# Layer 0 attention: half-row maxima products, rotary turn by transfer, high and low parts on other engines

**Profile.** How to read it: one execution, slowest core, us unless ns; L and a number is a source line. 1 busy time by engine, 2 the same in 40 slices (tenths; PEclk the granted TensorE clock), 3 DMA queues, 4 the chain that set the end, 5 groups by cost and what they waited for, 6 DMA issues and landing times. The chain is left out here.

```text
span 2355.8 us, 30254 instructions
## 1 busy us (share of the span) xinstructions
PE 1857.3 (79%) x9058; PEld 893.1 (38%) x9058; DVE 1773.8 (75%) x3815; ACT 1002.6 (43%) x1963; POOL 866.3 (37%) x707
## 2 busy tenths in 40 slices
PE   4989889889555699659996955998556888829997
PEld 2434334333244233422324422334511333427775
DVE  4788888887555687359974667883368999869998
ACT  1334333333242367126991102663155666425553
POOL 3566666666403022130001021221104666534443
PEclk8999999999777799678997977997686988859998
DMA  2000000000001311051100004110011000020000
GB/s 88 3 5 6 3 5 5 3 5 3 28 1 45 108 43 29 12 173 29 42 22 2 1 29 134 43 43 3 19 28 27 0 0 0 0 91 1 0 0 18
DMA packets 71123, 64.53 MB, mean 27 GB/s; under 512 B 20978, under 2 KB 65524, under 8 KB 70356
## 3 DMA queue, kind: packets, MB, share of 16 engines
q1 hardware_dynamic: 70996, 63.00, 8.8%
HBM read 37.27 MB, written 19.92 MB: 24 GB/s over the span
## 5 line engine op out<-in xcount | busy, mean ns | idle before, releaser
L2188 ACT ACTIVATE l0a_core_probs<-bank 128x512 f32<-128x512 f32 x256 | 152.0, 597 | 325.2 <-PE bank L2101 319.3
L538 PE MATMUL bank<-stg_k_st,stg_q_st 48*128 48x512 bf16 (+3 forms) x768 | 171.8, 348 | 53.5 <-PEq L266 48.5
L1503 POOL TENSOR_TENSOR l3scan_hc<-l3scan_state,l3scan_c_sb 128x512 f32<-128x512 f32 x128 | 162.1, 1269 | 81.9 <-DVE l3scan_state L1485 73.2
L554 PE MATMUL bank<-stg_q_st,stg_k_st 64*128 64x512 bf16 (+3 forms) x768 | 166.2, 335 | 24.8 <-ACT l1a_core_probs L610 7.9
L2028 DVE TENSOR_REDUCE l0a_core_rowmax<-bank 128x1 f32<-128x512 f32 x256 | 168.8, 664 | 18.9 <-PE bank L2008 17.3
L1443 PE MATMUL bank<-l3scan_hc,ident 128*128 128x512 f32 x256 | 152.7, 687 | 30.1 <-DVE l3m_zs L1495 21.0
L591 DVE TENSOR_REDUCE l1f_core_rowmax<-bank 128x1 f32<-128x512 f32 x256 | 154.4, 670 | 10.2 <-PE bank L538 10.1
L2218 POOL TENSOR_TENSOR l0a_core_total<-l0a_core_total,l0a_core_probs 128x1024 f32<-128x1024 f32 x64 | 155.1, 2423 | 8.6 <-ACT l0a_core_probs L2188 1.6
L610 ACT ACTIVATE l1f_core_probs<-bank 128x512 f32<-128x512 f32 x256 | 138.0, 602 | 44.7 <-PE bank L554 41.4
L2008 PE MATMUL bank<-l0a_core_k_hi,l0a_core_q_split 128*128 128x512 f32 x256 | 150.2, 595 | 8.1 <-DVE l0a_core_rowmax L2028 5.1
L1485 DVE TENSOR_TENSOR_SCAN l3scan_state<-l3scan_decay,bank 128x512 f32<-128x512 f32 x128 | 153.9, 1207 | 1.5 <-ACT l3scan_decay L1465 1.5
(11 more groups left out here) (498 smaller groups left out, 4308.5 us busy)
## 6 DMA issues: line engine op xcount, KB each, us to landing
l3g_w<-in_l3f_w SPq DMA_DIRECT2D x18, 256.0 KB, 5.8
stg_q_st<-l1a_q_scr SPq DMA_DIRECT2D x32, 96.0 KB, 2.5
stg_k_st<-l1a_k_scr SPq DMA_DIRECT2D x32, 96.0 KB, 2.5
stg_q_st<-l1f_q_scr SPq DMA_DIRECT2D x32, 96.0 KB, 2.5
stg_k_st<-l1f_k_scr SPq DMA_DIRECT2D x32, 96.0 KB, 2.5
stg_q_st<-l2a_q_scr SPq DMA_DIRECT2D x32, 96.0 KB, 2.5
stg_k_st<-l2a_k_scr SPq DMA_DIRECT2D x32, 96.0 KB, 2.5
l3m_bc<-l3dt_part SPq DMA_DIRECT2D x48, 64.0 KB, 2.0
```

The costliest lines, as they stand in the source:

```text
L538: nc.tensor.matmul(bank_of["m", n][:, 0:keys_to(qt)], q_st[g][half(r), j, qt * P:(qt + 1) * P], k_st[g][half(r), j, 0:keys_to(qt)], start= ...
L554: nc.tensor.matmul(bank_of["e", n][:, q_from(kt):SEQ], k_st[g][with_max(r), j, kt * P:(kt + 1) * P], q_st[g][with_max(r), j, q_from(kt):SE ...
L1503: nc.gpsimd.tensor_tensor(hc[n % HC_RING][:, :], state[n % RING][:, :], c_sb[n % RING][:, :], ALU.mult).then_inc(hc_done, 1)
L2188: nc.scalar.activation(probs[p % 2][:, kt, h, :], e_bank[(p + s + (s >= SUM_AT)) % 2][:, :], ACT.Exp, scale=scale).then_inc(exp_done, 1)
```

**Timings so far.**

- Time, median of 3: 2359.67 us (2358.38 to 2360.65)
- Profiled execution: time / span: 2357.7 / 2355.8 us
- Busy over the span: PE / DVE / ACT / POOL: 1857.3 / 1773.8 / 1002.6 / 866.3 us
- Layer 0 attention core: first and last exponential: 65.8 and 610.7 us
- Row maxima (L2028), 256 of them: 168.8 us busy, mean 664 ns
- Exponentials (L2188), 256 of them: 152.0 us busy, idle before them 325.2 us

**Computes.**

```python
def _rotate_half(t):
    t1, t2 = (t[..., :DH // 2], t[..., DH // 2:])
    return jnp.concatenate([-t2, t1], axis=-1)
...
q = (x @ Wq).reshape(B, L, H, DH)
k = (x @ Wk).reshape(B, L, KV, DH)
v = (x @ Wv).reshape(B, L, KV, DH)
...
q = q * cos + _rotate_half(q) * sin
k = k * cos + _rotate_half(k) * sin
qg = q.reshape(B, L, KV, G, DH)
scale = DH ** (-0.5)
attn = jnp.einsum('bqkgd,bskd->bkgqs', qg, k) * scale
attn = jax.nn.softmax(attn, axis=-1)
out = jnp.einsum('bkgqs,bskd->bqkgd', attn, v).reshape(B, L, H * DH)
return out @ Wo
```

**Modification.** The turned projections go; the turn is made by four transfers that swap blocks of 32 rows of the product with the sine (whose rows are swapped on loading). The maxima products contract one half of the rows each, with the high part of the query alone, and the two heads of a row tile follow each other. The high parts are made by ScalarE and the key's low part by GpSimd, no longer by VectorE. The last of GpSimd's three sums of probabilities moves to the start of the next unit, and the low parts stand between the first and the second.

```diff
-WITH_KEYS = 13
-WITHOUT_KEYS = 11
-SHARED0 = 2 * 4 + 2 + 2 * A_STEPS + 1
+WITH_KEYS = 11
+WITHOUT_KEYS = 10
+SHARED0 = 3 + 2 + 2 * A_STEPS + 1
+SWAP = 32
...
-            loads = [(wq[:, :], "l0a_wq"), (wq_turned[:, :], "l0a_wq_turned"), (cos[:, :], "l0a_cos"), (sin[:, :], "l0a_sin"),
-                     (wk[:, :, :], "l0a_wk"), (wk_turned[:, :, :], "l0a_wk_turned"), (wv[:, :], "l0a_wv"), (wo[:, :, :], "l0a_wo")]
+            loads = [(wq[:, :], dram["l0a_wq"]), (cos[:, :], dram["l0a_cos"]), (wk[:, :, :], dram["l0a_wk"])]
+            loads += [(sin[SWAP * i:SWAP * (i + 1), :], dram["l0a_sin"][SWAP * (i ^ 1):SWAP * (i ^ 1) + SWAP, :]) for i in range(P // SWAP)]
+            loads += [(wv[:, :], dram["l0a_wv"]), (wo[:, :, :], dram["l0a_wo"])]
...
-                q = [("q", rope, i) for i in range(2)] if is_real(rope) else []
-                k = [("k", rope, i) for i in range(2)] if is_real(rope) and keyed(rope) else []
+                q = [("q", rope, 0)] if is_real(rope) else []
+                k = [("k", rope, 0)] if is_real(rope) and keyed(rope) else []
                 m = [("m", ahead, s) for s in range(A_STEPS)] if is_real(ahead) else []
-                return q[0:1] + m[0:1] + q[1:2] + k[0:1] + m[1:2] + k[1:2] + out + m[2:]
+                return q + m[0:2] + k + out + m[2:]
...
                 if what == "q":
-                    mm = nc.tensor.matmul(out[:, :], (wq, wq_turned)[s][:, p * P:(p + 1) * P], env.xT[:, bass.ts(b, SEQ)], start=True, stop=True)
+                    mm = nc.tensor.matmul(out[:, :], wq[:, p * P:(p + 1) * P], env.xT[:, bass.ts(b, SEQ)], start=True, stop=True)
                 elif what == "k":
-                    mm = nc.tensor.matmul(out[:, :], (wk, wk_turned)[s][:, kv, :], env.xT[:, bass.ts(b, SEQ)], start=True, stop=True)
+                    mm = nc.tensor.matmul(out[:, :], wk[:, kv, :], env.xT[:, bass.ts(b, SEQ)], start=True, stop=True)
                 elif what == "m":
-                    h, qt = divmod(s, TPS)
...
+                    qt, h = divmod(s, 2)
                     if s == 0:
                         wait_unit(pe, q_low, (b, p), 2, 2)
                         wait_keys(pe, k_high, (b, p), 1)
-                    mm = nc.tensor.matmul(out[:, :], q_split[p % Q_SLOTS][:, h, qt * P:(qt + 1) * P], k_hi[kv][:, :],
+                    mm = nc.tensor.matmul(out[:, :], q_split[p % Q_SLOTS][half[h], h, qt * P:(qt + 1) * P], k_hi[kv][half[h], :],
...
-                    ins = nc.vector.tensor_tensor((q_t if what == "q" else k_t)[s][:, :], src[:, :], (cos, sin)[s][:, :], ALU.mult)
+                    straight, _, turned = q_t if what == "q" else k_t
+                    nc.vector.tensor_tensor(straight[:, :], src[:, :], cos[:, :], ALU.mult)
+                    ins = nc.vector.tensor_tensor(turned[:, :], src[:, :], sin[:, :], ALU.mult)
                 elif what == "m":
                     dve.wait_ge(put, count(n) + 1)
-                    ins = nc.vector.tensor_reduce(rowmax[p % 2][:, s:s + 1], src[:, :], AX.X, ALU.max)
+                    col = TPS * (s % 2) + s // 2
+                    ins = nc.vector.tensor_reduce(rowmax[p % 2][:, col:col + 1], src[:, :], AX.X, ALU.max)
...
-                pool.wait_ge(taken, count(use_of(listed, what, 1)) + SHARED)
+                pool.wait_ge(taken, count(use_of(listed, what, 0)) + SHARED)
+                if what == "q":
+                    wait_unit(pool, q_swapped, unit, 64, 64)
+                else:
+                    wait_keys(pool, k_swapped, unit, 64)
...
-            def dve_q_high(dve, unit):
+            def act_q_high(act, unit):
                 b, p = unit
-                wait_unit(dve, q_added, unit, 1, 1)
-                wait_unit(dve, e_ready, at(b, p, -Q_SLOTS), A_STEPS, A_STEPS)
...
                 for h in range(2):
-                    nc.vector.tensor_copy(q_split[p % Q_SLOTS][half[h], h, :], q_f[p % 2][half[h], :]).then_inc(q_high, 1)
...
-            def dve_k_high(dve, unit):
+            def act_k_high(act, unit):
                 b, p = unit
-                wait_keys(dve, k_added, unit, 1)
-                wait_unit(dve, e_ready, at(b, p, PAIRS_PER_KV - 1 - PAIRS), A_STEPS, A_STEPS)
-                nc.vector.tensor_copy(k_hi[p // PAIRS_PER_KV][:, :], k_f[:, :]).then_inc(k_high, 1)
-
-            def dve_k_low(dve, unit):
+                wait_keys(act, k_added, unit, 1)
+                wait_unit(act, e_ready, at(b, p, PAIRS_PER_KV - 1 - PAIRS), A_STEPS, A_STEPS)
+                nc.scalar.copy(k_hi[p // PAIRS_PER_KV][:, :], k_f[:, :]).then_inc(k_high, 1)
+
+            def pool_k_low(pool, unit):
                 kv = unit[1] // PAIRS_PER_KV
-                wait_keys(dve, k_high, unit, 1)
+                wait_keys(pool, k_high, unit, 1)
                 for h in range(2):
-                    nc.vector.tensor_tensor(k_lo[kv][half[h], h, :], k_f[half[h], :], k_hi[kv][half[h], :], ALU.subtract).then_inc(k_low, 1)
+                    nc.gpsimd.tensor_tensor(k_lo[kv][half[h], h, :], k_f[half[h], :], k_hi[kv][half[h], :], ALU.subtract).then_inc(k_low, 1)
...
-                return {("turn", 0): 2, ("q", 0): 0, ("q", 1): 1, ("k", 0): 1, ("k", 1): 2}.get((use[0], use[2]), use[2])
+                return {("turn", 0): 2, ("q", 0): 0, ("k", 0): 1}.get((use[0], use[2]), use[2] // 2 * 2)
...
-                    if s == 2 and is_real(rope):
-                        dve_q_high(dve, rope)
-                    if s == 4 and is_real(rope) and keyed(rope):
-                        dve_k_high(dve, rope)
                     if 3 <= s < 3 + PIECES and is_real(last):
                         dve_invert(dve, last, s - 3)
-                    if s == 6 and is_real(rope) and keyed(rope):
-                        dve_k_low(dve, rope)
...
+                    if s == 3 and is_real(rope):
+                        act_q_high(act, rope)
+                    if s == 4 and is_real(rope) and keyed(rope):
+                        act_k_high(act, rope)
                     if s == 6 and is_real(rope):
                         act_q_copy(act, rope)
...
             def pool_unit(pool, b, p):
-                u, rope, acc = PAIRS * b + p, at(b, p, 3), total[p % 2]
+                rope = at(b, p, 3)
+                if is_real(at(b, p, -1)):
+                    pool_total(pool, at(b, p, -1), 3)
                 if is_real(rope):
                     for what in "qk" if keyed(rope) else "q":
                         pool_rope(pool, rope, numbered(b, p), what)
+                wait_unit(pool, s_ready, at(b, p, -2), 1, 1)
+                pool_total(pool, (b, p), 1)
+                if is_real(rope):
+                    pool.wait_ge(pool_step, 2 * number((b, p)) + 1)
                     pool_q_low(pool, rope)
                     wait_unit(pool, q_low, rope, 2, 2)
-                wait_unit(pool, s_ready, at(b, p, -2), 1, 1)
-                for kt in range(1, TPS):
-                    pool.wait_ge(exp_done, A_STEPS * u + 2 * (kt + 1))
-                    if kt > 1:
-                        pool.wait_ge(pool_step, 2 * u + kt - 1)
-                    add = nc.gpsimd.tensor_tensor(acc[:, :, :], acc[:, :, :] if kt > 1 else probs[p % 2][:, 0, :, :], probs[p % 2][:, kt, :, :], ALU.add)
-                    add.then_inc(summed if kt == TPS - 1 else pool_step, 1)
+                    if keyed(rope):
+                        pool_k_low(pool, rope)
+                        wait_keys(pool, k_low, rope, 2)
+                pool_total(pool, (b, p), 2)
+
+            def pool_total(pool, unit, kt):
+                u, i = number(unit), unit[1] % 2
+                pool.wait_ge(exp_done, A_STEPS * u + 2 * (kt + 1))
+                if kt > 1:
+                    pool.wait_ge(pool_step, 2 * u + kt - 1)
+                add = nc.gpsimd.tensor_tensor(total[i][:, :, :], total[i][:, :, :] if kt > 1 else probs[i][:, 0, :, :], probs[i][:, kt, :, :], ALU.add)
+                add.then_inc(summed if kt == TPS - 1 else pool_step, 1)
...
+            def sp_swap(sp, unit, listed, what):
+                b, p = unit
+                sp.wait_ge(taken, count(use_of(listed, what, 0)) + SHARED)
+                _, swapped, turned = q_t if what == "q" else k_t
+                for i in range(P // SWAP):
+                    sp.dma_start(swapped[SWAP * i:SWAP * (i + 1), :], turned[SWAP * (i ^ 1):SWAP * (i ^ 1) + SWAP, :]).then_inc(
+                        q_swapped if what == "q" else k_swapped, 16)
+
             def sp_unit(sp, b, p):
                 turn, rope = at(b, p, 1), at(b, p, 3)
+                if is_real(rope):
+                    for what in "qk" if keyed(rope) else "q":
+                        sp_swap(sp, rope, numbered(b, p), what)
                 if is_real(turn):
...
-                        if use[0] in "qk" and use[2] == 1:
-                            if use[0] == "q":
-                                dve_q_high(dve, use[1])
-                            else:
-                                dve_k_high(dve, use[1])
```

(38 more changed lines are left out.)

**Outcome.** About level: a run takes 0.43% more time than it did.

The change made the kernel slower: 2369.67 us (median of 8, 2365.53 to 2374.04) against 2359.66 us (median of 8, 2357.64 to 2363.35), a ratio of 1.0043, 95% interval 1.0034 to 1.0052.

A forecast was written before the change was run, and what follows sets the result against it. TensorE and VectorE, holding each other in order, bound the core's 17.1 us unit; with GpSimd close behind TensorE, a unit of about 14.6 us saves 2.5 us, 80 us over 32. Predicted 2280 us, range 2235 to 2325.

The forecast's parts named there:

- GpSimd was judged by its average: Layer 0 attention core: GpSimd gains 1.3 us a unit to 12.5; products and exponentials three units on absorb part of its wait.
- The unit of 14.6 us: Layer 0 attention core: expected time of one head pair's unit, 2.5 us less than 17.1; 32 units give 80 us.
- The work that leaves VectorE: Core: key's low part 2.2 us, query's high part 1.1, key's about 0.4; 3.7 us a unit, leaving about 10.
- The work that leaves TensorE: Core: turned projections 1.3 us a unit and, if half-row products overlap, part of the maxima; 2 us, leaving about 13.6.
- The half rows: Maxima products on TensorE: if two half-row products overlap, part of the maxima's time goes, within TensorE's 2 us a unit.
- The transfer: Before GpSimd's work in a unit with keys: four copies of 64 KB, estimated at 2.5 to 3 us.
- The rival named: ScalarE waits before the query's high part, stopping exponentials some 4 us, plus 0.5 us a unit: 2375 us; slower 0.04.
- The start: Start of the attention stage: three transfers join its chain and weight loads go, about even.

**Why the prediction was wrong.**

The forecast was 2280 us, faster with a chance of 0.93; measured were 2369.67 us against 2359.66 us, 0.43% slower.

**The main cause.** The change put the key's low part, 2.6 us of GpSimd's time in every second unit, between the first and the second of GpSimd's three sums of probabilities. TensorE needs the last of these sums early in the next unit. GpSimd's chain there (waiting for the swap transfers, adding query and key, first sum, query's low part, key's low part, two more sums) ends 1.8 to 3.5 us after TensorE has run out of work, in 14 of the units. That wait, 41.8 us in all, replaced the one that the change had removed: 47.3 us in which TensorE waited for VectorE, held 4.4 us at a time by the same low part. With this step alone moved to GpSimd's next unit, nothing else changed, the kernel took 2301.5 us; with it alone back on VectorE, 2327.2 us; left out altogether, 2298.4 us. Two smaller waits came beside the long one, 21.3 us for ScalarE's exponentials and 5.0 us for the query's low part, so that TensorE stood idle 69.1 us in the core where it had been 48.2 us.

**The step that failed: GpSimd was judged by its average, and its wait was said to be absorbed.** The prediction put GpSimd at 12.5 us a unit behind TensorE's 13.6, named the 14.7 us in a row in a unit with keys, and then let products and exponentials "three units on" absorb the wait. Query and key are needed that late; the sums that stand behind them in GpSimd's order are needed at once. The average hid both units: in one GpSimd worked 15 us nearly without a pause, in the other it sat idle 3.8 us waiting for exponentials. The unit of 14.6 us, one above TensorE's 13.6, had no term for this stop; measured were 17.4 us (557.3 over 32), and 15.4 us (491.9) with the key's low part moved.

**The work that leaves VectorE** was counted nearly rightly: 3.7 us a unit or 118 us were forecast, and between the first and the last exponential VectorE went from 440.6 to 340.0 us busy. It did not show in the time while the unit with keys was held elsewhere.

**The work that leaves TensorE was oversized.** It was put at 2 us a unit, 64 us. TensorE's busy time in the core fell from 496.7 to 488.2 us, by 8.4 us. Two things ate into it: the half rows, and the clock, which was at 0.50 for 88 us of the core instead of 68 us.

**The half rows were taken as a gain and are a cost.** With the products over all rows put back the kernel took 2349.95 us, 20 us less, and TensorE was busy 466.4 instead of 488.2 us. Two half-row products overlap, but with the full-row products in front and behind, the sequence takes 1.09 us instead of 0.93 us, 0.16 us in each pair.

**The transfer was undersized.** It was put at 2.5 to 3 us. From the end of VectorE's product (331.03) to GpSimd's start behind the transfer (335.02) it took 4.0 us, of which the four copies took 2.46 us to issue one after the other; GpSimd then waited another 1.8 us before it could add the key. With the transfers left out the kernel took 2328.0 us, so they cost 42 us in this order, about half of it through TensorE's waits for ScalarE's exponentials, which were gone with them. This was the second largest term.

**The clock was not in the sum.** The stops bring the granted clock to 0.50, so a stop costs more than its length: taking 2.6 us out of the chain gave 68 us over 16 pairs of units, 4.3 us a pair. In the core 30 us of that was shorter idle time of TensorE and 35 us the same products done faster, with the clock at 1.00 from 100 to 500 us where it had been 0.91.

**The rival named had nearly the right time, by luck, and mostly the wrong place.** It said 2375 us by ScalarE standing before the query's high part. There it stood 2.0 us in all. It stood 23.1 us before the key's high part, and 45.7 us, in 15 units, before the copy that needs the query's low part, which GpSimd now makes behind its first sum. TensorE's 21.3 us of waits for exponentials go with these: with the transfers left out both were gone. That is a part of the loss, as the rival had it, but not the largest. And with the high parts put back on VectorE, one and two steps later, the kernel took 2399.2 us, so in this order that move was no loss.

**The start** was said to come out even. The first exponential came 7.6 us earlier (58.2 instead of 65.8 us).

**What stays open.** The core accounts for 4.8 us of the profiled difference; 11.7 us lie in stages that the change does not touch, and they vary by 14 us between profiles, so how much of the 10 us between the medians is the core's is not settled. The 68, 42 and 20 us of the key's low part, the transfers and the half rows were each measured alone, out of the same kernel; they share TensorE's waits and its clock and must not be added up. That the query's low part now stands behind GpSimd's first sum was tested by no run. Why the clock was low for 88 us with half rows and 71 us with full ones was not isolated.

**What to carry to other kernels.**

- When work moves to an engine with low average use, write down that engine's order in the busiest unit, and ask when each result behind the new work is wanted. A result wanted three units later must not stand before one wanted at once; here the same two instructions cost 68 us or nothing by their place alone.
- If two kinds of unit alternate, put movable work into the lighter one: the idle 3.8 us of GpSimd was one unit away.
- Where a stop recurs, look at the granted clock behind it before sizing what its removal is worth.
- Before making products narrower, time the sequence from the product in front to the second one behind, not the pair alone.

**What the runs showed of the hardware.**

- Two half-row products, one on rows 0 to 63 and one on rows 64 to 127, overlap: together 0.50 us against 0.62 us for two over all rows, at the full clock. Between full-row products such a pair costs time all the same: from the start of the product in front to the start of the second one behind, 1.09 us against 0.93 us with full rows.
- At stops of TensorE of 1.8 to 3.5 us the granted clock was at 0.50 for 3.4 to 10.2 us each; with waits of at most 1.4 us between 100 and 500 us, in the run with the key's low part moved, it stayed at 1.00 there. The longest single wait does not settle it: in the run without the key's low part, with waits of at most 1.4 us, it still fell to 0.50 six times, for 3.4 us each.
- VectorE's copies of 64x512 from SBUF to SBUF took 0.42 us (median; 0.41 to 0.43 wherever GpSimd stood idle), but 3.28 us for two beside a GpSimd sum, and up to 2.50 us for one. The key's low part, with two inputs in SBUF, took VectorE 1.63 to 2.72 us an instruction before the change; GpSimd did it in 1.26 to 1.28 us. The Trainium skill, "Advanced Engine Details and Errata", section "GPSIMD Details", says that GpSimd shares a read and a write interface with VectorE and conflicts with its instructions in a two-port mode or with two inputs in SBUF. The traces agree, by these numbers.
